# A transformer stage whose ScalarE, VectorE and GpSimd loops take eight tiles a turn in place of two

## What was changed

ScalarE, VectorE and GpSimd use a new driver. It writes out the first four pairs, loops ten times over a body of four pairs (the eight tiles of one batch), and writes out the rest. The counter is now h, and a pair in the body is At(4, h, k), which stands for 4h + k. Arithmetic on it goes on in Python; a remainder or a quotient whose divisor goes into the step is split there, so that the position of a tile in its batch is a constant. Where a number is needed, `value` emits step * h + offset. The batch, h % 2, is still worked out in a register. TensorE and SyncE keep their loops.

```diff
+class At:
+    def __init__(self, step, reg, off):
+        self.step, self.reg, self.off = step, reg, off
+
+    def __add__(self, k):
+        return At(self.step, self.reg, self.off + k)
...
+    def __mul__(self, k):
+        return At(self.step * k, self.reg, self.off * k)
...
+    def __mod__(self, k):
+        return self.off % k if self.step % k == 0 else self.value() % k
+
+    def __floordiv__(self, k):
+        return At(self.step // k, self.reg, self.off // k) if self.step % k == 0 else self.value() // k
+
+    def value(self):
+        return self.step * self.reg + self.off
+
+def value(x):
+    return x.value() if isinstance(x, At) else x
...
+        def pairs_by_batch(eng, prologue, pair):
+            EACH = QT // PAIR
+            prologue()
+            for u in range(EACH):
+                pair(u)
+            with eng.Fori(1, B * DEPTH - 1) as h:
+                for u in range(EACH):
+                    pair(At(EACH, h, u))
+            for u in range(GROUPS_B - EACH, GROUPS_B + 4):
+                pair(u)
...
-                    dve.wait_ge(s_sq, 2 * n + 1)
+                    dve.wait_ge(s_sq, value(2 * n + 1))
...
-                        src = xa[lo:lo + 64, ds(b, 1), ds(at + sh, P)].rearrange("p b t -> p (b t)")
+                        src = xa[lo:lo + 64, ds(value(b), 1), ds(at + sh, P)].rearrange("p b t -> p (b t)")
...
-                pairs(dve, prologue, pair)
+                pairs_by_batch(dve, prologue, pair)
```

More of the change, by code:

```diff
@@ L61, in wait, with __sub__ @@
         self.eng.wait_ge(self.sem, self.base + self.n)
+class At:
[3 more added lines that the diff above has]
+        return At(self.step, self.reg, self.off + k)
+    __radd__ = __add__
+    def __sub__(self, k):
+        return self + (-k)
+    def __mul__(self, k):
+        return At(self.step * k, self.reg, self.off * k)
+    __rmul__ = __mul__
+    def __mod__(self, k):
[6 more added lines that the diff above has]
+    return x.value() if isinstance(x, At) else x
 def front(nc, ctx, A, M):
@@ L1173, in _ @@
                 nc.gpsimd.memset(xb[:], 0.0).then_inc(s_const, 1)
-                pool.wait_ge(s_fix, 32)
-                pool.wait_ge(s_const, 3)
+                pool.wait_ge(s_fix, value(32))
+                pool.wait_ge(s_const, value(3))
                 def rotated_k(u, d):
                     n = tile(u, d)
-                    pool.wait_ge(s_qn, 2 * n + 4)
+                    pool.wait_ge(s_qn, value(2 * n + 4))
                     if exists(u, d - 1):
-                        pool.wait_ge(s_rk, n)
-                        pool.wait_ge(s_f, filled_by_pair(TK_, u, d - 1, 1))
+                        pool.wait_ge(s_rk, value(n))
+                        pool.wait_ge(s_f, value(filled_by_pair(TK_, u, d - 1, 1)))
                         pool.sem_inc(M["passed"], 1)
@@ L1191, in rotated_k @@
                             ALU.mult).then_inc(s_sin, 1)
-                    pool.wait_ge(s_sin, 3 * n + 3)
+                    pool.wait_ge(s_sin, value(3 * n + 3))
                     nc.gpsimd.tensor_tensor(rs[:], rs[:], rc[:], ALU.add).then_inc(s_rk, 1)
                 def next_rotary(u, d):
-                    pool.wait_ge(s_sc, 16 * layer(u, d + QT) + 16)
+                    pool.wait_ge(s_sc, value(16 * layer(u, d + QT) + 16))
                     pool.sem_inc(M["passed"], 1)
@@ L1203, in layer_normed @@
                 def layer_normed(m):
-                    pool.wait_ge(s_wf, 64 * (m // GROUPS_L) + 64)
-                    pool.wait_ge(s_rd, m + 1)
+                    pool.wait_ge(s_wf, value(64 * (m // GROUPS_L) + 64))
+                    pool.wait_ge(s_rd, value(m + 1))
                     pool.sem_inc(M["passed"], 1)
@@ L1215, in prologue @@
                 def prologue():
-                    pool.wait_ge(s_sc, 16)
+                    pool.wait_ge(s_sc, value(16))
                     for i in range(4):
@@ L1219, in prologue @@
                                                 ALU.mult).then_inc(s_rot, 1)
-                    pool.wait_ge(s_rot, 4)
+                    pool.wait_ge(s_rot, value(4))
                     rotated(0, 0)
@@ L1230, in pair @@
                             rotated(u, d + 2)
-                pairs(pool, prologue, pair)
+                pairs_by_batch(pool, prologue, pair)
             @block.tensor
@@ L1456, in stage @@
                     b, at = n // QT % B, n % QT * P
-                    act.wait_ge(s_fo, u + d // PAIR + 1)
+                    act.wait_ge(s_fo, value(u + d // PAIR + 1))
                     act.sem_inc(M["passed"], 1)
-                    act.wait_ge(s_v, 2 * n + 2)
+                    act.wait_ge(s_v, value(2 * n + 2))
                     for lo, sh in ((0, 1), (64, 0)):
-                        src = xa[lo:lo + 64, ds(b, 1), ds(at + sh, P)].rearrange("p b t -> p (b t)")
+                        src = xa[lo:lo + 64, ds(value(b), 1), ds(at + sh, P)].rearrange("p b t -> p (b t)")
                         nc.scalar.copy(xst[lo:lo + 64, d % 2, :], src).then_inc(s_xst, 1)
@@ L1466, in halo @@
                     n, p = tile(u, d), d % 2
-                    act.wait_ge(s_s, n + 1)
+                    act.wait_ge(s_s, value(n + 1))
                     if exists(u, d - 1):
-                        act.wait_ge(s_c, emptied_by_pair(TK_, u, d - 1, 1))
+                        act.wait_ge(s_c, value(emptied_by_pair(TK_, u, d - 1, 1)))
                     act.sem_inc(M["passed"], 1)
@@ L1479, in squares @@
                     if i == 0 and exists(u, d - 1):
-                        act.wait_ge(s_1, N_STEPS * n - N_STEPS + 4)
+                        act.wait_ge(s_1, value(N_STEPS * n - N_STEPS + 4))
                         act.sem_inc(M["passed"], 1)
-                    act.wait_ge(s_q, 2 * n + i + 1)
+                    act.wait_ge(s_q, value(2 * n + i + 1))
                     nc.scalar.activation(sq[:, BH * i:BH * (i + 1), :], ps[:, 2 * BANK * i:2 * BANK * (i + 1)],
@@ L1487, in v_out @@
                     n, p = tile(u, d), d % 2
-                    act.wait_ge(s_v2[p], 128 * (n - p) - 256 + V2_CREDIT)
-                    act.wait_ge(s_v2[1 - p], 128 * (n + p) - 256 + V2_CREDIT)
+                    act.wait_ge(s_v2[p], value(128 * (n - p) - 256 + V2_CREDIT))
+                    act.wait_ge(s_v2[1 - p], value(128 * (n + p) - 256 + V2_CREDIT))
                     act.sem_inc(M["passed"], 1)
                     for i in range(2):
-                        act.wait_ge(s_v, 4 + 2 * n + i + 1)
+                        act.wait_ge(s_v, value(4 + 2 * n + i + 1))
                         out_of_ring(i, vt[:, ds(n % V_SLOTS, 1), i, :])
@@ L1497, in turned_out @@
                     for i in range(2):
-                        act.wait_ge(s_f, filled_by_pair(what, u, d, i))
+                        act.wait_ge(s_f, value(filled_by_pair(what, u, d, i)))
                         out_of_ring(i, dst(slice(4 * i, 4 * i + 4)))
                 def exps(u, d):
-                    act.wait_ge(s_sub, tile(u, d) + 1)
+                    act.wait_ge(s_sub, value(tile(u, d) + 1))
                     act.sem_inc(M["passed"], 1)
@@ L1517, in shifted @@
                     b, at = m // (T // GROUP) % B, m % (T // GROUP) * GROUP
-                    act.wait_ge(s_yo, 2 * m + 3)
+                    act.wait_ge(s_yo, value(2 * m + 3))
                     act.sem_inc(M["passed"], 1)
                     for lo, sh in ((0, 1), (64, 0)):
-                        src = xb[lo:lo + 64, ds(b, 1), ds(at + sh, GROUP)].rearrange("p b t -> p (b t)")
+                        src = xb[lo:lo + 64, ds(value(b), 1), ds(at + sh, GROUP)].rearrange("p b t -> p (b t)")
                         nc.scalar.copy(xs[lo:lo + 64, :], src).then_inc(s_x, 1)
                 def squared(m):
-                    act.wait_ge(s_xc, m + 1)
+                    act.wait_ge(s_xc, value(m + 1))
                     nc.scalar.activation(xq[:], xc[:], ACT.Square).then_inc(s_xq, 1)
@@ L1529, in gelu @@
                     o, n_ = CH[c]
-                    act.wait_ge(s_a, 3 * m + c + 1)
+                    act.wait_ge(s_a, value(3 * m + c + 1))
                     nc.scalar.activation(gel[0:n_, c, :], gate_bank(c)[0:n_, 0:GROUP], ACT.Gelu,
@@ L1534, in prologue @@
                 def prologue():
-                    act.wait_ge(s_const, 3)
-                    act.wait_ge(s_un, 4)
+                    act.wait_ge(s_const, value(3))
+                    act.wait_ge(s_un, value(4))
                     halo(0, 0)
@@ L1576, in pair @@
                                 gelu(two, c)
-                pairs(act, prologue, pair)
+                pairs_by_batch(act, prologue, pair)
             @block.vector
@@ L1583, in rotated_q @@
                     n = tile(u, d)
-                    st = Steps(dve, s_1, N_STEPS * n)
+                    st = Steps(dve, s_1, value(N_STEPS * n))
                     q = ps[:, 0:2 * BANK].rearrange("p (h e) -> p h e", e=BD)
                     if exists(u, d - QT):
```

(58 more changed lines are left out.)

## The computation

```python
x = L0_attn_x
xn = _layernorm(x, axis=-1)
x = x + _L0_attn_ref(xn, ...) + _L0_ffn_ref(xn, ...)
# _L0_ffn_ref: 16 heads of 64, windows of 32 tokens, inner size 341
for i in range(DEPTH):                       # DEPTH = 6
    x = attn_layer(shift_tokens(x), Wqkv[i], q_scale[i], k_scale[i], Wo[i]) + x
    x = ffn_layer(shift_tokens(x), ln_g[i], ln_b[i], W1[i], b1[i], W2[i], b2[i]) + x
# attn_layer: q, k l2-normed and scaled, rotary, softmax of q k over the own window and the
# one before, times v, then Wo.  ffn_layer: layer norm, W1, a * gelu(gate), W2.
```

## Baseline

| | |
|---|---|
| time, median of 3 runs | 3671.88 us (3668.37 to 3675.6) |
| profiled execution | 3675.4 us, span 3673.6 us |
| instructions in the profile | 109646 |
| TensorE busy | 2771.0 us (75%) |
| VectorE busy | 2912.4 us (79%) |
| ScalarE busy | 2978.6 us (81%) |
| GpSimd busy | 810.5 us (22%) |
| instruction loading | queue q8: 107 packets, 1.75 MB; queue q14: 89 packets, 0.73 MB |

### Its profile

One profiled execution on the slowest core, in us unless ns is written; L12 is line 12 of the kernel. 1 busy time (PEld: TensorE's weight loads), 2 busy tenths in 40 slices (PEclk: granted clock), 3 DMA queues, 4 the chain that ended last, 5 costly groups with the idle time before them and its releaser, 6 DMA issues. The chain is left out here.

```text
span 3673.6 us, 109646 instructions
## 1 busy us (share of the span) xinstructions
PE 2771.0 (75%) x41202; PEld 1911.0 (52%) x41203; DVE 2912.4 (79%) x5796; ACT 2978.6 (81%) x5825; POOL 810.5 (22%) x576
## 2 busy tenths in 40 slices
PE   5356666665656656666899999999999999999986
PEld 3144444444444444453666666666666666666654
DVE  5899888889998998876777777777777777777773
ACT  4899999999999999955777777777777777777773
POOL 0000000000000000004434344343434434344340
PEclk7566556666666666568999999999999999999997
DMA  0000000000000000002222222222222222222220
GB/s 23 6 7 7 8 7 7 6 6 8 7 8 8 8 8 7 5 12 81 55 53 74 52 65 62 64 59 51 74 52 65 63 63 60 50 74 52 64 52 31
DMA packets 93508, 134.37 MB, mean 37 GB/s; under 512 B 32512, under 2 KB 34688, under 8 KB 92928
## 3 DMA queue, kind: packets, MB, share of 16 engines
q1 hardware_dynamic: 93312, 131.89, 14.6%
HBM read 20.62 MB, written 1.05 MB: 6 GB/s over the span
## 5 line engine op out<-in xcount | busy, mean ns | idle before, releaser
L423 ACT ACTIVATE junk_act<-scores,points 128x1024 bf16<-128x1024 f32 x512 | 581.0, 1138 | 21.1 <-DVE points L500 21.1
L358 PE MATMUL ps<-k_stack,q_stack 72*128 72x512 bf16 x512 | 229.2, 566 | 420.6 <-DMA k_stack<-k_parts 226.4
L371 PE MATMUL ps<-q_stack,k_stack 72*128 72x128 bf16 x2048 | 406.1, 286 | 177.9 <-ACT exps_t_a L438 174.1
L1506 ACT ACTIVATE exps_b<-ps,less_max,rnorm_q_scaled 128x64 f32<-128x64 f32 x1536 | 465.5, 443 | 6.2 <-DVE less_max L1666 4.7
L1185 POOL TENSOR_TENSOR k_cos<-k_normed,rotary_scaled 128x1024 f32<-128x1024 f32 x96 | 226.5, 2359 | 919.2 <-PE ps L1267 676.3
L373 PE MATMUL ps<-minus_ident,drops 128*128 128x128 bf16 x2048 | 409.4, 288 | 0.0
L371 PEld LDWEIGHTS ps<-q_stack,k_stack 72*128 72x128 bf16 x2048 | 273.5, 135 | 254.3 <-issue 238.9
L1248 PE MATMUL ps<-w_qkv,x_tile 128*128 128x512 f32 x768 | 383.8, 603 | 24.1 <-DMA w_o<-b_wo 16.3
L438 ACT ACTIVATE exps_t_a<-ps 128x512 f32<-128x512 f32 x512 | 282.0, 589 | 94.8 <-PE ps L373 94.8
L657 POOL COPY v_head<-v_a 128x64 f32<-128x64 f32 x32 | 7.6, 238 | 1552.4 <-PE ps L386 1525.4
L470 DVE TENSOR_SCALAR_CACHE_REDUCE scores<-ps 128x1024 f32<-128x1024 f32 x256 | 309.0, 1217 | 36.0 <-PE ps L358 35.7
(11 more groups left out here) (208 smaller groups left out, 6639.7 us busy)
## 6 DMA issues: line engine op xcount, KB each, us to landing
v_windows<-v_tok SPq DMA_DIRECT2D x1536, 64.0 KB
w_qkv<-b_wqkv SPq DMA_DIRECT2D x18, 512.0 KB, 3.6
q_stack<-q_parts SPq DMA_DIRECT2D x288, 16.0 KB
k_stack<-k_parts SPq DMA_DIRECT2D x288, 16.0 KB
w_o<-b_wo SPq DMA_DIRECT2D x6, 512.0 KB, 3.6
w<-b_w SPq DMA_DIRECT2D x6, 341.0 KB, 3.1
w<-b_w SPq DMA_DIRECT2D x6, 192.0 KB, 2.8
x<-x_t SPq DMA_DIRECT2D x1, 1024.0 KB, 5.0
```

The lines of the kernel that those rows point to most:

```text
L358: mm = nc.tensor.matmul(ps[:, BANK * (2 * (j % 2) + h):BANK * (2 * (j % 2) + h + 1)], qs[:, n % SLOTS, P * j:P * (j + 1)], ks[:, n % SLOTS ...
L371: nc.tensor.matmul(out, ks[:, n % SLOTS, P * c:P * (c + 1)], qs[:, n % SLOTS, P * j:P * (j + 1)], start=True, stop=False)
L423: nc.scalar.activation(junk_a[:, j % 2, :], S[:, g, j, :], ACT.Sign, bias=at, accum_out=cnt[:, g, k, j:j + 1]).then_inc(s_ct, 1)
L1506: ins = nc.scalar.activation(pe_[:, h, :], ps[:, at:at + 2 * WIN], ACT.Exp, bias=less[:, h:h + 1], scale=rq[:, d % 2, h:h + 1])
```

## Timing with the edit

The kernel now needs 0.59% more time.

The change made the kernel slower: 3693.05 us (3683.24 to 3702.99, six runs) against 3670.12 us for the kernel before in the same runs, a ratio of 1.0059 with a 95% interval of 1.0037 to 1.0081. The profiled execution took 3699.76 us, with a span of 3698.0 us.

A forecast was written before the change was run, and what follows sets the result against it. TensorE, 91% busy in the transformer stage's steady stretch, was taken as nearest to a bound, so only hand-offs could shrink. 3671.9 less 4 us (3 from turns, 1 from other hand-offs) gave 3668 us, 8 in 10 between 3646 and 3686.

The forecast's parts named there:

- The rival: Transformer-stage loop turns: the longer body no longer stays in place, ten stops of up to 4.1 us, 3713 us; slower given 0.22.
- The step that the address work shows no gap on any engine: Transformer-stage pair loop: register arithmetic for addresses hides behind running instructions on every engine, with no visible gap to gain.
- The term for the turns: VectorE ahead of q_cos: about 30 fewer turns at 0.44 us give 13 us, a quarter counted, about 3 us.
- The expected gain of 4 us: Transformer stage: about 3 us from fewer VectorE turns plus 1 us for shorter hand-offs elsewhere, taken off 3671.9 us.

## Afterwards

### Why the prediction was wrong

**The main cause.** The prediction forecast 3668 us, 3646 to 3686 with 8 in 10, and 3693.05 were measured. On VectorE and ScalarE a loop body of eight tiles no longer stays loaded. At each of nine turns back ScalarE stood for about 2.4 us and VectorE for 3.2 us, while the instruction queue moved 11.6 packets more a turn than before; TensorE waited 2.6 us for them and then ran some 6.8 us at half clock, 3.4 us of lost time; a wait of 1.0 us that it has in other pairs fell away. One turn cost 5.0 us, and fixed addresses gave back 1.7 us in the four pairs between turns: 3.3 us net, nine times. With all pairs written out, so that nothing turns back, the kernel took 3643.78 us; with four tiles a turn, half the body, 3665.39 us and stops of 0.5 us; the kernel before took 3670 to 3672 us and the change 3693.05 us.
**The rival: if the body is loaded anew, each of ten turns costs the longest unexplained stop, 4.1 us, and the time is 3713 us.** This rival was the right mechanism with a bare price. The stop itself was shorter, 2.4 to 3.2 us; the half clock after it, about 3.4 us of lost time, was not in the sum at all, nor were the 17 us (40 pairs x 0.42) that the fixed addresses gave. Nine turns x 5.0 = 45 us less 17 is 28 us, of which the drain gave some back; 3713 overshot because the gain was taken as nothing. That its 10 x 4.1 = 41 us lies near the 45 us is luck: the 4.1 us were a single stop of GpSimd, which does not stop at its turns, and a stop longer than the real ones stood in for the lost clock.

**The step that the address work shows no gap on any engine, so that its removal gives nothing.** Wrong, and it was readable before. VectorE's addition into stream_b comes right behind TensorE's output projection, and TensorE waits for it ahead of transposing the probabilities, `ps<-ident,exps_b` (5.4 us in 20 waits from 2000 to 3400 us; after the change none is listed). The source view of that line before the change, then after it (count: ns minimum/median/maximum), from 2000 to 3400 us:

```profile
L1695 DVEq FUSED_REGOPS  x140: 74/150/236, 1999.9 to 3387.3; - x140
L1695 DVE TENSOR_TENSOR stream_b<-stream_a,ps x70: 271/280/291, 2000.4 to 3387.4; 128x128 f32 x70
```

```profile
L1740 DVEq FUSED_REGOPS  x69: 69/69/155, 1999.9 to 3395.1; - x69
L1740 DVE TENSOR_TENSOR stream_b<-stream_a,ps x69: 269/289/291, 2000.3 to 3395.4; 128x128 f32 x69
```

Two register operations ahead of every addition, one of about 0.23 us and one of 0.07 (150 ns is the middle between the two kinds), became one of 69 ns, 0.23 us less. The timeline shows where it lands. Before:

```profile
2622.59 1.95 PE L1342 MATMUL ps<-ctx_bt,w_o 128*128 128x128 f32 x16
...
2624.96 0.29 DVE L1695 TENSOR_TENSOR stream_b<-stream_a,ps 128x128 f32 x1 [0.80 <-PE ps L1342]
```

After:

```profile
2760.47 1.95 PE L1387 MATMUL ps<-ctx_bt,w_o 128*128 128x128 f32 x16
...
2762.57 0.29 DVE L1740 TENSOR_TENSOR stream_b<-stream_a,ps 128x128 f32 x1 [1.01 <-PE ps L1387]
```

The addition started 0.42 us behind the end of the projection (2622.59 + 1.95), and now 0.15 us. That is where TensorE's pair gets shorter: counted from its first matmul `ps<-hidden,w`, the two groups of these transposes start at 4.32 and 21.81 us in this pair before, and at 4.05 and 21.38 after, and the whole pair gained 0.42 us. That the fixed addresses gave it and not the missing turns is shown by the kernel with four tiles a turn, whose addresses are in registers: its pairs stayed at 40.0 to 40.3 us. No run changed this one addition by itself. Register operations behind a wait were not hidden by anything here, as the engine was idle in that wait. A wait row names the matmul and puts all of the idle time down to it, up to the start of the addition, so they look like part of a hand-off.

**The term for the turns: thirty fewer give VectorE 13 us, of which a quarter, 3 us, counts.** Too generous: with half of the turns gone and register addresses kept, eight tiles took 160.57 us against 160.51, so the 0.44 us at a turn was on no path. The reason that the prediction gave, ScalarE still busy with ctx_bt, fits that and was not tested by itself. The expected gain of 4 us therefore had the wrong source: the turns gave nothing, the addresses more than was granted, and the loss at the long turns ate both.

**What stays open.** Fixed addresses on VectorE alone made the undisturbed pair 39.9 us, on all three engines 39.70, on ScalarE and GpSimd alone 40.27, longer than the 40.12 of before; how they combine was not taken apart. GpSimd's turn was not tried by itself; it shows no stop behind its branch, and where it and ScalarE looped over eight tiles, TensorE's new waits name ScalarE. Why the low clock lasted shorter where VectorE alone stopped, and did not come at all at four of the nine turns, is not settled either.

### What to carry to other kernels

Before a loop body is made longer, ask of each engine by itself whether the body still stays loaded: the instruction queue's packets per turn, and the time from the loop's branch to the next instruction, show it. A wait row can give that stop another name: VectorE's was put down to "issue" here, and with VectorE alone by eight tiles at six of nine turns to a ScalarE instruction that had long ended. Either keep the body short enough (two pairs here: no stop) or have no turn at all (written out: 0.8% faster than before); in between lies the worst place here. Look at register operations that sit between a wait and the instruction that it guards, above all where another engine waits for that instruction.

### What the runs showed that was not expected

A stop of 2.6 us cost TensorE more in clock than in waiting: it ran at 0.50 of the clock for much of the following 8 us (2.00 us for two matmuls that take 1.02). Two stops side by side cost no more than one: ScalarE's alone cost 5.2 us a turn, both together 5.0, VectorE's alone 2.1. VectorE and ScalarE, which had ended 2668.93 and 2669.79, started again within 0.04 us of each other, at 2672.15 and 2672.19; what joins them stays open.
